# Macaron block: the last feed-forward spread over both partition halves, the first block loaded in four transfers and the last stored in two

## The edit

In stage 32 the four tiles of tokens lie on both partition halves: tiles 0 and 1 on partitions 0 to 63, tiles 2 and 3 on partitions 64 to 127, 256 columns each. The input matmuls, the bias, the 16 inner steps, the split and the output matmuls of that stage follow this layout; VectorE's additions to `res` wait for two output tiles of a pair. Block 31 is stored in two transfers of 512 KB, and block 0 is loaded in four transfers of 256 KB, each with a semaphore of its own.

```diff
+        s_l0 = [sem(f"s_l0{i}") for i in range(TILES)]
...
         def halves(j):
+            if j == NB:
+                return slice(0, P)
             return slice(0 if j < 0 or on(j - 1) else M, P if on(j + 2) else M)
+
+        def columns(j):
+            return slice(0, BLK // 2 if j == NB else BLK)
...
-            load(0)
+            for t in range(TILES):
+                eng.dma_start(res[0][:, t, :], xv[0][:, t, :]).then_inc(s_l0[t], 16)
             load(1)
...
-                if on(j - 1):
+                if j == NB:
+                    for t in (0, 2):
+                        e.wait_ge(s_fadd[0], 4 * (j - 1) + t + 2)
+                        eng.dma_start(ov[j - 1][:, t:t + 2, :], res[(j - 1) % SLOTS][:, t:t + 2, :]).then_inc(s_st[(j - 1) % SLOTS], 16)
+                elif on(j - 1):
                     store(j - 1)
...
             def hidden(j, i):
-                eng.activation(ffr[i % 2][p, :], ffs[p, :], ACT.Relu,
+                w = columns(j)
+                eng.activation(ffr[i % 2][p, w], ffs[p, w], ACT.Relu,
                                bias=b1c[p, i:i + 1], scale=w1c[p, i:i + 1]).then_inc(s_hr, 1)
...
             def stats(n, b, t):
-                if n == L1:
-                    e.wait_ge(s_ld[b % SLOTS], 16 * (b // SLOTS + 1))
+                if n == L1 and b == 0:
+                    e.wait_ge(s_l0[t], 16)
+                elif n == L1:
+                    e.wait_ge(s_ld[b % SLOTS], 16 * (b // SLOTS + (b % SLOTS > 0)))
...
             def hidden(j, i):
-                eng.scalar_tensor_tensor(psum[p, :], r[p, :], w2c[p, i:i + 1], psum[p, :],
+                eng.scalar_tensor_tensor(psum[p, w], r[p, w], w2c[p, i:i + 1], psum[p, w],
                                          ALU.mult, ALU.add).then_inc(s_hm, 1)
...
             def ff_out(half, b, t):
                 r = res[b % SLOTS]
+                if half == 0 and b == NB - 1:
+                    e.wait_ge(s_fo[half], 4 * b + (2 if t % 2 == 0 else 4))
                 e.wait_ge(s_fo[half], 4 * b + t + 1)
...
             def ff_in(j, part, slots=(0, 1)):
+                if j == NB:
+                    e.wait_ge(s_tr[0], 4 * NB)
+                    for c in range(C // D // PARTS * part, C // D // PARTS * (part + 1)):
+                        for n in range(2):
+                            for r in range(4):
+                                d = slice(D * r, D * r + D)
+                                op = eng.matmul(att[M * n:M * n + M, r, 0:M], win[d, c, :], xf[0][d, 2 * n:2 * n + 2, c, :],
+                                                start=c == 0, stop=c == C // D - 1)
+                    if part == PARTS - 1:
+                        op.then_inc(s_fi, 1)
+                    return
...
             def ff_out(j, t, slots=(0, 1)):
+                if j == NB:
+                    if t >= 2:
+                        return
+                    e.wait_ge(s_ul, j + 2)
+                    o = [take("o0", NB - 1, t + 2 * n) for n in range(2)]
+                    w = slice(t * P, t * P + P)
+                    for i, (l, r) in enumerate(((ffh, wo_h), (ffh, wo_l), (ffl, wo_h))):
+                        for n in range(2):
+                            d = slice(M * n, M * n + M)
+                            op = eng.matmul(o[n], l[d, w], r[d, :], start=i == 0, stop=i == 2)
+                            if i == 2:
+                                op.then_inc(s_fo[0], 1)
+                    return
```

More of the change, by code:

```diff
@@ L299, in _ @@
             for b in range(NB - SLOTS, NB):
-                e.wait_ge(s_st[b % SLOTS], 16 * (b // SLOTS + 1))
+                e.wait_ge(s_st[b % SLOTS], 16 * (b // SLOTS + 1 + (b == NB - 1)))
         @block.gpsimd
@@ L455, in ff_bias @@
                 e.wait_ge(s_small, ALL_SMALL)
-                eng.activation(ffs[p, :].rearrange("p (t r i) -> p r t i", t=TILES, r=4),
-                               att[p, :, 0:P].rearrange("p r (t i) -> p r t i", t=TILES),
+                w = columns(j)
+                eng.activation(ffs[p, w].rearrange("p (t r i) -> p r t i", r=4, i=D),
+                               att[p, :, 0:w.stop // 4].rearrange("p r (t i) -> p r t i", i=D),
                                ACT.Identity, bias=binc[p, 0:1]).then_inc(s_fs, 1)
@@ L471, in sums @@
                     e.wait_ge(s_po, 4 * min(j, NB - 1) + 3)
-                copy(ffh[p, :], psum[p, :], s_uh)
+                copy(ffh[p, columns(j)], psum[p, columns(j)], s_uh)
             def channels(b, t):
@@ L694, in hidden @@
             def hidden(j, i):
-                p, r = halves(j), ffr[i % 2]
+                p, r, w = halves(j), ffr[i % 2], columns(j)
                 e.wait_ge(s_hr, hid(j, i))
@@ L698, in hidden @@
                     e.wait_ge(s_small, ALL_SMALL)
-                    eng.tensor_scalar(psum[p, :], r[p, :], w2c[p, 0:1], b2c[p, 0:1], ALU.mult, ALU.add).then_inc(s_hm, 1)
+                    eng.tensor_scalar(psum[p, w], r[p, w], w2c[p, 0:1], b2c[p, 0:1], ALU.mult, ALU.add).then_inc(s_hm, 1)
                     return
                 e.wait_ge(s_hm, hid(j, i) - 1)
-                eng.scalar_tensor_tensor(psum[p, :], r[p, :], w2c[p, i:i + 1], psum[p, :],
+                eng.scalar_tensor_tensor(psum[p, w], r[p, w], w2c[p, i:i + 1], psum[p, w],
                                          ALU.mult, ALU.add).then_inc(s_hm, 1)
@@ L707, in sums @@
                 e.wait_ge(s_uh, j + 2)
-                lo_part(ffl[p, :], psum[p, :], ffh[p, :], s_ul)
+                w = columns(j)
+                lo_part(ffl[p, w], psum[p, w], ffh[p, w], s_ul)
             def ff_out(half, b, t):
                 r = res[b % SLOTS]
+                if half == 0 and b == NB - 1:
+                    e.wait_ge(s_fo[half], 4 * b + (2 if t % 2 == 0 else 4))
                 e.wait_ge(s_fo[half], 4 * b + t + 1)
```

## The computation

```python
def ffn(x, Win, bin_, W1, b1, W2, b2, Wout, bout):
    s = jnp.einsum('btd,dm->btm', x, Win) + bin_            # M = 64
    h = jax.nn.relu(s[..., None] * W1 + b1)                 # INNER = 16 for each of the 64
    g = jnp.einsum('btmh,mh->btm', h, W2) + b2
    return jnp.einsum('btm,md->btd', g, Wout) + bout

def attn(x, w_attn, w_proj):
    q, k, v = jnp.split(x @ w_attn, 3, axis=-1)             # 16 heads of 32
    # q, k = elu(.) + 1; causal linear attention, S += k^T v, z += k
    # y_t = q_t S_t / (q_t z_t + 1e-6)
    return y @ w_proj

x = x + 0.5 * ffn(layernorm(x), ...)
x = x + attn(layernorm(x), w_attn, w_proj)
x = x + 0.5 * ffn(layernorm(x), ...)
```

## Baseline

| what | before |
|---|---|
| time, median of 3 (lowest to highest) | 2392.15 us (2391.7 to 2393.62) |
| profiled execution, its own time | 2391.91 us |
| profiled execution, span | 2390.1 us |
| TensorE busy | 2294.7 us, 96% |
| VectorE busy | 1940.2 us, 81% |
| ScalarE busy | 1426.8 us, 60% |
| GpSimd busy | 812.3 us, 34% |
| store of one block (1024 KB), issue to landing | 4.7 us |
| load of one block (1024 KB), issue to landing | 5.3 us |
| bias of the last feed-forward (L456), 64 x 512 | 0.69 us |
| granted clock, 2355.9 to 2359 us | 0.50 |
| granted clock, 2359 to 2362.1 us | 0.72 |
| granted clock, 2379 us to the end | 0.50 |

### Profiler output for the unedited kernel

The page is one execution under the profiler, slowest core; times in us unless marked ns, Lnnn a source line. Parts: engine busy times, 40 slices in busy tenths (PEclk is TensorE's granted clock), DMA queues, the critical chain, the costliest instruction groups (busy, mean ns, idle before and its releaser), DMA issues.

```text
span 2390.1 us, 74560 instructions
## 1 busy us (share of the span) xinstructions
PE 2294.7 (96%) x32450; PEld 1763.3 (74%) x32450; DVE 1940.2 (81%) x3346; ACT 1426.8 (60%) x2267; POOL 812.3 (34%) x864
## 2 busy tenths in 40 slices
PE   3999999999999999999999999999999999999995
PEld 3777777777777777777777777777777777777773
DVE  6678888888888888888888988888988888887766
ACT  5555656555656555656655656655656655656654
POOL 5233233333333333333333333333333333333311
PEclk7999999999999999999999999999999999999997
DMA  5001102111101111111111111111111111110110
GB/s 172 20 20 37 55 20 56 55 55 37 55 20 56 55 55 38 55 34 42 55 55 40 52 38 38 55 55 44 48 38 38 56 55 49 43 38 20 37 38 36
DMA packets 49592, 111.51 MB, mean 47 GB/s; under 512 B 8177, under 2 KB 10225, under 8 KB 45170
## 3 DMA queue, kind: packets, MB, share of 16 engines
q1 hardware_dynamic: 49266, 106.74, 15.3%
HBM read 72.12 MB, written 34.60 MB: 45 GB/s over the span
## 4 chain that ended last, share of the span: by engine, by line
PE 74%; DVE 15%; issue 4%; POOL 4%; ACT 1%; SPq 1%; DMA 0%; DVEq 0%; POOLq 0%; ACTq 0%
PE bank L993 33%; PE att L993 13%; PE att L1011 6%; PE att L1085 5%; PE att L1110 5%; DVE st L664 3%; DVE res L714 3%; DVE acc_psum L702 2%; PE att L1101 2%; PE bank L1036 2%; PE bank L1073 2%; POOL z L358 2%; PE att L1027 2%; PE bank L1121 1%; DVE xf L692 1%
## 5 line engine op out<-in xcount | busy, mean ns | idle before, releaser
L449 ACT ACTIVATE xhat<-res,nmr,rstd 128x512 f32<-128x512 f32 x384 | 302.2, 808 | 353.8 <-DVE nmr L672 291.0
L464 ACT ACTIVATE ffr<-ffs,b1c,w1c 128x512 f32<-128x512 f32 (+1 forms) x544 | 427.9, 812 | 20.5 <-DVE acc_psum L702 13.9
L702 DVE SCALAR_TENSOR_TENSOR acc_psum<-ffr,w2c,acc_psum 128x512 f32<-128x512 f32 (+1 forms) x510 | 382.6, 750 | 48.8 <-ACT ffr L464 27.6
L362 POOL TENSOR_SCALAR_AFFINE_SELECT A<-A 128x512 f32<-128x512 f32 x256 | 157.0, 638 | 705.0 <-ACT A L426 705.0
L350 POOL TENSOR_TENSOR res<-res,hbout 128x512 f32<-128x512 f32 x256 | 352.2, 1393 | 4.0 <-ACT xhat L449 3.4
L664 DVE BATCH_NORM_STATS2 st<-res 128x6 f32<-128x512 f32 x384 | 260.7, 679 | 16.7 <-DMA res<-in_L_attn_x_dram 11.0
L358 POOL TENSOR_TENSOR z<-qT,z 128x512 f32<-128x512 f32 x128 | 165.9, 1296 | 268.6 <-DVE zc L744 118.3
L993 PE MATMUL att<-xh,wa_h 128*128 128x512 f32 x584 | 235.2, 403 | 1.9 <-DVE xl L681 1.9
L993 PE MATMUL att<-xh,wa_l 128*128 128x512 f32 x584 | 231.3, 396 | 0.0
L993 PE MATMUL att<-xl,wa_h 128*128 128x512 f32 x584 | 231.2, 396 | 0.0
L993 PE MATMUL bank<-wa_h,xh 128*128 128x512 f32 x504 | 214.7, 426 | 0.5 <-issue 0.5
(11 more groups left out here) (128 smaller groups left out, 4967.2 us busy)
## 6 DMA issues: line engine op xcount, KB each, us to landing
res<-in_L_attn_x_dram SPq DMA_DIRECT2D x32, 1024.0 KB, 5.3
xf<-scratch SPq DMA_DIRECT2D x128, 256.0 KB, 4.4
out_dram<-res SPq DMA_DIRECT2D x32, 1024.0 KB, 4.7
scratch<-rden SPq DMA_DIRECT2D x128, 8.0 KB, 1.5
kT<-in_L_attn_w_attn_dram SPq DMA_DIRECT2D x1, 1024.0 KB, 5.3
qT<-in_L_attn_w_attn_dram SPq DMA_DIRECT2D x1, 1024.0 KB, 10.9
v<-in_L_attn_w_attn_dram SPq DMA_DIRECT2D x1, 1024.0 KB, 14.2
A<-in_L_attn_w_proj_dram SPq DMA_DIRECT2D x4, 256.0 KB, 14.0
```

Source lines behind the costliest of these rows:

```text
L362: eng.affine_select(out=A[:, h, :, :], in_=A[:, h, :, :], compare_op=ALU.is_ge, fill=0.0, base=0, pattern=[[0, 4], [1, P]], channel_multip ...
L449: eng.activation(xhat[t % 2][:, :], res[b % SLOTS][:, t, :], ACT.Identity, bias=nmr[:, n, b % 2, t:t + 1], scale=rstd[:, n, b % 2, t:t + 1 ...
L464: eng.activation(ffr[i % 2][p, :], ffs[p, :], ACT.Relu, bias=b1c[p, i:i + 1], scale=w1c[p, i:i + 1]).then_inc(s_hr, 1)
L702: eng.scalar_tensor_tensor(psum[p, :], r[p, :], w2c[p, i:i + 1], psum[p, :], ALU.mult, ALU.add).then_inc(s_hm, 1)
```

## Timing with the edit

Change in run time: -0.21%.

| | before | after |
|---|---|---|
| median of 16 runs each (lowest to highest) | 2392.38 us (2390.3 to 2395.93) | 2387.3 us (2383.87 to 2392.2) |
| ratio, 95% interval | | 0.9979 [0.9971, 0.9987] |
| profiled execution, its own time | 2391.91 us | 2386.61 us |
| profiled execution, span | 2390.1 us | 2384.9 us |

The kernel became 5.1 us faster (3.1 to 6.9 by the interval). The forecast was 8.2 us.

A forecast was written before the change was run, and what follows sets the result against it. TensorE sets the pace for most of the span; past 2351 us one serial chain does. Gains 4.0 + 0.7 + 0.7 + 2.8 = 8.2 us off 2392.15 gave 2384.0 us, range 2380.5 to 2387.3.

The forecast's parts named there:

- input matmuls: Matmuls before the last feed-forward's inner steps: 128 records in 6.06 us become 256 of half the columns, 5.3 us; gain 0.7 us.
- head: Kernel start: three more DMA issues at about 0.5 us each, but the awaited weight load has unchanged bytes; counted as nothing.
- sixteen inner steps: Last feed-forward: a step every 0.60 us instead of ScalarE's 0.85 us, giving back 4.0 us.
- bias and the two splits: Before and behind the inner steps, some 0.7 us each: columns halve, giving 0.7 us together.
- output matmuls and additions: Behind the inner steps: parallel row halves finish about 2.7 us earlier, but three additions queue at 0.7 us each; 1.2 us left.
- last store: Kernel end: half as large, issued while the first half travels, saving about 1.6 us of 4.8.
- the way to slower: 256 matmuls keep 47 ns each (6.0 us lost), weight load 1.5 us later, 6.8 us gains stay: 2393 us; slower 0.02.

## Afterwards

### Why the prediction was wrong

The main cause of the 5.1 us gained is the tail, where the last feed-forward runs on 128 partitions and 256 columns instead of 64 and 512. What kept the gain from being 8.2 us is the head, which became longer. The tail, from the first input matmul of the last feed-forward to the end, took 25.87 us instead of 34.14, and 25.9 to 26.2 us in every kernel that has the change there. That is 8.27 us against a forecast of 8.2. The terms, as the two profiled executions have them:

| term | forecast | measured |
|---|---|---|
| sixteen inner steps | 4.0 us | 14.84 to 10.47 us: 4.37 |
| bias and the two splits | 0.7 us | 0.71 + 1.45 to 0.50 + 0.90 us: 0.76 |
| input matmuls | 0.7 us | 6.09 to 5.63 us: 0.46 |
| output matmuls and additions | 1.2 us | 6.19 to 4.88 us: 1.31 |
| last store | 1.6 us | 4.86 to 3.49 us: 1.37 |
| head | 0 | 2.31 us lost |

That the sum for the tail is met to 0.1 us is in part luck: single terms are off by up to 0.37 us and cancel, and in the kernel before with the cut alone the unchanged tail took 33.17 us instead of 34.14, against which the gain is 7.3 us.

- The inner steps were right in mechanism and nearly in size. A step of 256 columns was estimated at 0.48 us on VectorE and 0.60 us apart; the trace has 0.50 us, and twelve in 7.00 us, 0.59 us apart.
- The input matmuls, in front of the inner steps, were to gain 0.7 us. They gained 0.46 us, by two errors that cancel: 216 records took 3.54 us, 16 ns each at a granted clock of 0.52, where 128 took 6.02 us, 47 ns each at 0.50 and then 0.72. But then a gap of 1.33 us followed in which TensorE did nothing. Nor is the gain clear of scatter. The same 128 records took 5.06 us in the kernel before with the cut alone, with a granted clock of 0.54 in their first 3.1 us and 1.00 in the last 2 us, and that is nearly all by which its tail was shorter:

```profile
2355.63 5.06 PE L1016 MATMUL att<-xf,win 32*64 32x128 f32 x128 [5.06 <-DVE xf L697]
```

- The output matmuls and additions were right, 1.31 us for 1.2: the halves ran together, and the last three additions queued from 2379.53 to 2381.41 us.
- The last store was 0.2 us too large a term.
- The step that failed is the head: the three more DMA issues of block 0 were counted as nothing, since the weight load that the head waits for (the query weights) has unchanged bytes. That this load sets the head was right, to 0.03 us: in all eight profiled executions the first projection, the matmul with which the main loop starts, stands 35.39 to 35.42 us behind its landing. That the landing would stay was wrong. It moved from 28.31 to 30.61 us, and took the first projection along, 63.70 to 66.01 us.

The time of three more issues alone does not do it. With block 0 in one transfer and three small loads in their place the weights were issued at 17.37 us, as before (17.39), and the kernel took 2384.84 us, 0.9963 [0.9951, 0.9976]. Nor is it the cut of block 0 into four transfers by itself: issued by ScalarE, the four left the first projection at 63.90 us, and the kernel took 2383.03 us, 0.9959 [0.9947, 0.9972]. It is the cut on SyncE's queue. There block 1 was issued at 2.66 us instead of 1.28 and landed at 10.62 us instead of 9.55, the first of ten small weight loads behind it started 0.35 us later and held the queue for 3.05 us instead of 2.19, so that the second was issued at 10.46 us instead of 9.25. From that one to the query weights the queue took 8.13 to 8.27 us in all eight profiled executions, so they were issued at 18.73 us instead of 17.39; the other 0.96 us is their own load, which took 11.88 us instead of 10.92 and varied from 10.92 to 12.01 us. What releases the held issue, and why the cut prolongs the hold, is not shown. In the kernel before, the cut alone took it from 2392.71 to 2394.48 us, 1.0007 [0.9998, 1.0016], an interval that holds no change as well. Without the cut the changed kernel took 2385.75 us, 0.9972 [0.9961, 0.9984].

How much the head costs on average is less sure than that it costs. In the profiled execution it was 2.3 us, over four kernels with such a cut against three without 1.3 us. Each against the kernel before beside it, the three changed kernels with a cut on SyncE's queue gained 5.1, 5.8 and 6.1 us by the median, the three without one (9.7 us is the one in which ScalarE issues the four transfers) 7.0, 7.9 and 9.7 us, though the intervals of single kernels overlap. The terms add up only roughly: 8.3 us off the tail, or 7.3 us against the kernel before with the cut alone, whose unchanged tail took 33.17 us instead of 34.14, and 1.3 to 2.3 us back at the head give 5.0 to 7.0 us, and 5.1 us was measured with an interval from 3.1 to 6.9. Within it lies the scatter of the main loop, 2290.95 to 2296.01 us with the same code. The median fell on the upper end of the range, 2380.5 to 2387.3 us, and that is the second fault: the range left little room for a cost at the head, though the prediction had named one of 1.5 us as a part of the way to slower. (That way counted 6.8 us of the other gains as staying, where its own terms give 7.5.)

The early first tile, which the cut was there to bring, gained nothing either: the first statistics started at 3.48 us instead of 6.50 us, but the VectorE instruction that releases the first normalisation stands behind the statistics of two tiles of block 1 in VectorE's program, and it came at 12.26 us instead of 11.35. Nor would an earlier one help: with block 1 cut as well the first input matmuls started at 14.18 us instead of 16.23 before, and the first projection still started 35.41 us behind the landing of the query weights.

### What to carry to other kernels

- A serial stage at the end is worth spreading over idle partitions: halving the columns of a chain of dependent operations gave 4.4 us of 14.8, less than half, since a VectorE step took 0.76 us at 512 columns and 0.50 us at 256; by the line through these two, an estimate, 0.24 us of it does not depend on the columns.
- Loads at the head compete through one queue. Ask of each which transfer the head really waits for, and read its landing; a transfer cut up to bring its first part sooner can make that one later. Here the first part had no one waiting for it alone.
- If a block must be cut, another engine's queue may carry the parts; in this kernel, with ScalarE issuing them, that was the fastest form measured (2383.03 us), though its interval overlaps those of the forms with one transfer.

### What the runs showed of the hardware that was not expected

- Four loads of 256 KB on SyncE's queue, followed by one of 1024 KB, moved 270 to 288 GB/s between 3.5 and 7 us, two of 1024 KB 386 to 390, with the DMA engines 0.97 to 1.02 busy in both. Much of that is the choice of the window: before 3.5 us the cut loads had moved 136 to 140 GB/s against 74 to 81, and over the first 7 us it is 203 to 214 against 230 to 235. Why is not shown.
- The first of the small weight loads, behind the two blocks and the four parts of `win`, took 2.13 to 3.05 us to issue on SyncE's queue in all kernels but two (1.94 us with block 0 issued by ScalarE, 1.86 us with eight transfers of one tile each), the small ones after it 0.60 us.
- A run of small loads goes at the pace of its issues. Of ten loads of 0.2 to 4 KB the last nine take some 0.60 us each on SyncE's queue, while the DMA share from 12 to 16 us is 0.06:

```profile
12.00:16.00 4.00, 0.00 (x0) 0.00 (x0) 3.58 (x8) 3.18 (x5) 1.30 (x3) 1.00 0.06 3
```

  That is the window of the kernel before. The query weights stand behind these ten in the same queue.
- TensorE stopped for 1.04 to 1.59 us after 216 records of the 256 short input matmuls of the tail, in all six kernels with that code, and the trace names no releaser. The head has such a stop too, after 220 records (2.60 us in the kernel before). The Trainium skill, Runtime: NRT & Kernel Launch, Instruction fetch mechanics, says that each engine's instruction memory is refilled in blocks of 256 instructions; no run here tells whether such a refill is what TensorE waited for.
